# Graph attention: edge scores and their maximum per node in one loop, turned squared distances as one-hots, and scatters moved under the softmax loop

### What does this kernel compute?

```python
# x: [3125, 256] after layer norm; q, k, v = x @ Wq, x @ Wk, x @ Wv, as [N, 8, 32]
score = (q[dst] * k[src]).sum(-1) * 32 ** -0.5         # [E, 8]
best = segment_max(score, dst, N)                      # the maximum per node and head
p = exp(score - best[dst])
attended = segment_sum(p[..., None] * v[src], dst, N) / (segment_sum(p, dst, N) + 1e-8)
```

### What was edited?

`edge_scores` and the call of `segment_max` for this layer are replaced by one function, `score_max`, that does both in one loop over the steps: the scores are two to three steps ahead of the maximum. The f32 one-hots of VectorE are gone here: ScalarE makes the squared distances in bf16 once, TensorE turns them, and ScalarE makes the turned one-hot as relu(1 - distance). The product with the keys is done in two halves of two chunks. Of the scatters, 376 (166 and 210) are issued under `softmax_sum` and 46 under the network that follows it, and `collect` stands behind that network. `segment_max` stays for another layer.

```diff
--- before
+++ after
-def edge_scores(nc, c, name, kv_table, q, rec, blk, chunks, heads, scale, scores, v_sorted):
...
+def score_max(nc, c, name, kv_table, q, rec, blk, chunks, heads, scale, scores, v_sorted, best):
+
+    steps = chunks // BATCH
+    room = 128 // BATCH
+    assert 3 * heads <= room
+    with Stage(nc, name) as s:
+        rec_s = [s.sb(f"rec_s{h}", [EC, BATCH * FIELDS]) for h in range(SLOTS)]
+        idx_s = [s.sb(f"idx_s{h}", [EC, BATCH], I32) for h in range(SLOTS)]
...
+        away = [s.sb(f"away{h}", [EC, BATCH * 128], BF16) for h in range(SLOTS)]
+        oht = [s.sb(f"oht{h}", [P, BATCH * EC]) for h in range(2)]
+        prod = [s.sb(f"prod{h}", [EC, BATCH * D]) for h in range(2)]
+        parts = [s.sb(f"parts{h}", [EC, 128], BF16) for h in range(2)]
+        turned = [s.sb(f"turned{h}", [128, EC], BF16) for h in range(2)]
+        rest = s.sb("rest", [EC, BATCH * heads])
+        top = [s.sb(f"top{h}", [P, BATCH * heads]) for h in range(2)]
+        select = s.sb("select", [128, BATCH * heads * 128], BF16)
+        ident_b = s.sb("ident_b", [EC, EC], BF16)
+        far = s.sb("far", [EC, 512], BF16)
+        ps = [s.ps(f"ps{u}", [P, heads * EC]) for u in range(2)]
+        ps_q = [s.ps(f"ps_q{h}", [EC, 2 * D]) for h in range(2)]
+        ps_t, ps_p = s.ps("ps_t", [P, 1024], BF16), s.ps("ps_p", [128, 1024], BF16)
...
+                def gather(st):
+                    pool.wait_ge(staged, 2 * st.k + 2)
+                    pool.sem_inc(go, 1)
+                    pool.wait_ge(multiplied[1], done(st, SLOTS))
+                    pool.sem_inc(go, 1)
+                    pool.wait_ge(saved[st.slot], 16 * (st.turn + 1))
+                    pool.sem_inc(go, 1)
+                    for u in range(BATCH):
+                        pool.indirect_dma_start(rows[st.slot][:].rearrange("p (u f) -> p u f", u=BATCH)[:, u, :], None, kv_table,
+                                                bass.IndirectOffsetOnAxis(ap=idx_s[st.slot][:, u:u + 1], axis=0)
+                                                ).then_inc(landed[st.slot], 16)
+                for k in range(SLOTS):
+                    gather(Step(0, k))
+                nc.gpsimd.memset(select[:], 0.0).then_inc(selects, 1)
+                for part in range(3):
+                    pool.wait_ge(selects, part + 1)
+                    view = select[:].rearrange("p (u h n) -> p u h n", u=BATCH, h=heads)
+                    nc.gpsimd.affine_select(out=view, in_=view, compare_op=ALU.not_equal, fill=1.0, base=-part * heads,
+                                            pattern=[[-room, BATCH], [-1, heads], [0, 128]],
+                                            channel_multiplier=1).then_inc(selects, 1)
+                loops = (steps - SLOTS) // SLOTS
+                with pool.Fori(1, loops) as i:
+                    for r in range(SLOTS):
+                        gather(Step(i, r))
+                for k in range(loops * SLOTS, steps):
+                    gather(Step(k // SLOTS, k % SLOTS))
+
...
+                def make(st):
+                    act.wait_ge(staged, 2 * st.k + 2)
+                    act.wait_ge(peaks[BATCH - 1], done(st, SLOTS))
+                    for u in range(BATCH):
+                        ins = nc.scalar.activation(away[st.slot][:, u * 128:u * 128 + P], c["iota"][:, 0:P], ACT.Square,
+                                                   bias=rec_s[st.slot][:, u * FIELDS + 1:u * FIELDS + 2], scale=-1.0)
+                    ins.then_inc(aways, 1)
+
+                def unveil(st):
+
+                    act.wait_ge(swung, done(st))
+                    act.wait_ge(spread[1], done(st, 2))
+                    at = st.slot % 2 * 512
+                    nc.scalar.activation(oht[st.slot % 2][:], ps_t[:, at:at + 512], ACT.Relu, bias=c["ones"][0:P, 0:1],
+                                         scale=-1.0).then_inc(opened, 1)
+
+                def keep(st):
+                    act.wait_ge(flipped, done(st))
+                    act.wait_ge(peaks[BATCH - 1], done(st, 2))
+                    at = st.slot % 2 * 512
+                    nc.scalar.copy(turned[st.slot % 2][:], ps_p[:, at:at + EC]).then_inc(kept, 1)
+
+                def store(st):
+                    act.wait_ge(scored, done(st))
+                    nc.scalar.copy(scores[:, st.chunks(heads)], val_s[st.slot][:]).then_inc(stored, 1)
+
+                def body(st):
+                    with_ahead(st, 3, steps, make)
+                    with_ahead(st, 3, steps, unveil)
+                    with_ahead(st, 1, steps, keep)
+                    store(st)
+                    with_ahead(st, 6, steps, stage)
+
...
+                def multiply(st, h):
+                    dve.wait_ge(spread[h], done(st))
+                    if h == 0:
+                        dve.wait_ge(landed[st.slot], 16 * BATCH * (st.turn + 1))
+                        dve.wait_ge(scored, done(st, 2))
+                    V.scalar_tensor_tensor(prod[st.slot % 2][:, h * 2 * D:(h + 1) * 2 * D].rearrange("p (u f) -> p u f", u=2),
+                                           ps_q[h][:].rearrange("p (u f) -> p u f", u=2), float(scale),
+                                           keys(st, h), ALU.mult, ALU.mult).then_inc(multiplied[h], 1)
+
+                def total(st):
+                    dve.wait_ge(multiplied[0], done(st))
+                    dve.wait_ge(multiplied[1], done(st))
+                    dve.wait_ge(stored, done(st, SLOTS))
+                    dve.wait_ge(split, done(st, SLOTS))
+                    V.tensor_reduce(val_s[st.slot][:], prod[st.slot % 2][:].rearrange("p (h d) -> p h d", h=BATCH * heads),
+                                    AX.X, ALU.add).then_inc(scored, 1)
+
+                def cut(st, n):
+
+                    val = val_s[st.slot][:].rearrange("p (u h) -> p u h", u=BATCH)
+                    left = rest[:].rearrange("p (u h) -> p u h", u=BATCH)
+                    out = parts[st.slot % 2][:].rearrange("p (u r) -> p u r", u=BATCH)
+                    part = [out[:, :, k * heads:(k + 1) * heads] for k in range(3)]
+                    if n == 0:
+                        dve.wait_ge(scored, done(st))
+                        dve.wait_ge(flipped, done(st, 2))
+                        V.tensor_copy(part[0], val).then_inc(splits, 1)
+                        return
+                    dve.wait_ge(splits, 3 * st.k + n)
+                    if n == 1:
+                        dve.wait_ge(split, done(st, 1))
+                        V.tensor_tensor(left, val, part[0], ALU.subtract).then_inc(splits, 1)
+                    elif n == 2:
+                        V.tensor_copy(part[1], left).then_inc(splits, 1)
+                    else:
+                        V.tensor_tensor(part[2], left, part[1], ALU.subtract).then_inc(split, 1)
+
+                def reduce(st, u):
+                    dve.wait_ge(peaks[u], done(st))
+                    if u == 0:
+                        dve.wait_ge(merged, done(st, 2))
+                    V.tensor_reduce(top[st.slot % 2][:, u * heads:(u + 1) * heads], ps[u % 2][:].rearrange("p (h e) -> p h e", e=EC),
+                                    AX.X, ALU.max).then_inc(reduced[u], 1)
+
+                def merge(st, u, b):
+                    dve.wait_ge(reduced[u], done(st))
+                    if u == 0:
+                        dve.wait_ge(merged, done(st, 1))
+                    else:
+                        dve.wait_ge(merges, (BATCH - 1) * st.k + u)
+                    to = best[:, bass.ds(b * heads, heads)]
+                    V.tensor_tensor(to, to, top[st.slot % 2][:, u * heads:(u + 1) * heads], ALU.max
+                                    ).then_inc(merged if u == BATCH - 1 else merges, 1)
+
+                def body(st):
+                    tiles = tiles_of(nc, dve, mybir.EngineType.DVE, blk, st)
+                    reduce(st, 0)
+                    with_ahead(st, 2, steps, lambda x: multiply(x, 1))
+                    reduce(st, 1)
+                    merge(st, 0, tiles[0])
+                    with_ahead(st, 2, steps, total)
+                    reduce(st, 2)
+                    merge(st, 1, tiles[1])
+                    with_ahead(st, 2, steps, lambda x: cut(x, 0))
+                    reduce(st, 3)
+                    merge(st, 2, tiles[2])
+                    with_ahead(st, 2, steps, lambda x: cut(x, 1))
+                    with_ahead(st, 3, steps, lambda x: multiply(x, 0))
+                    with_ahead(st, 2, steps, lambda x: cut(x, 2))
+                    merge(st, 3, tiles[3])
+                    with_ahead(st, 2, steps, lambda x: cut(x, 3))
+
...
+                def swing(st):
+                    pe.wait_ge(aways, done(st))
+                    pe.wait_ge(opened, done(st, 2))
+                    for u in range(BATCH):
+                        at = st.slot % 2 * 512 + u * EC
+                        ins = nc.tensor.transpose(ps_t[:, at:at + EC], away[st.slot][:, u * 128:u * 128 + P], ident_b[:])
```

(170 more changed lines are left out.)

### What does the profiler show before the change?

One profiled execution on the slowest core, in us unless ns is written; L12 is line 12 of the kernel. 1 busy time (PEld: TensorE's weight loads), 2 busy tenths in 40 slices (PEclk: granted clock), 3 DMA queues, 4 the chain that ended last, 5 costly groups with the idle time before them and its releaser, 6 DMA issues. The chain is left out here.

```text
span 7794.9 us, 103122 instructions
## 1 busy us (share of the span) xinstructions
PE 5235.1 (67%) x23864; PEld 3827.8 (49%) x23865; DVE 4223.4 (54%) x13812; ACT 1334.9 (17%) x4629; POOL 3334.1 (43%) x3531
## 2 busy tenths in 40 slices
PE   5775557966658779887798555693444336667965
PEld 3113335644545557755687334473333333446954
DVE  7895553066679989963211555315444332366632
ACT  0000002121113322222122100322001001232211
POOL 3717771037777730000112677004775772372013
PEclk6886777988889999967799777695555555676578
DMA  0003332349950003310354333101212111000035
GB/s 27 2 4 101 105 103 57 100 144 314 313 175 2 2 19 126 125 42 12 132 189 161 108 105 104 23 0 42 53 52 30 26 26 18 15 8 3 0 119 177
DMA packets 326954, 616.46 MB, mean 79 GB/s; under 512 B 93790, under 2 KB 211387, under 8 KB 316560
## 3 DMA queue, kind: packets, MB, share of 16 engines
q0 software_dynamic: 149360, 314.71, 15.5%
q1 hardware_dynamic: 177036, 299.40, 11.4%
q10 hardware_dynamic: 404, 0.59, 0.0%
HBM read 505.74 MB, written 108.70 MB: 79 GB/s over the span
## 5 line engine op out<-in xcount | busy, mean ns | idle before, releaser
L685 PE MATMUL sum_ps<-sum_rows,sum_oh 128*125 128x257 f32 (+1 forms) x1760 | 646.1, 531 | 514.9 <-DMA sum_rows<-z,sum_idx_s 240.0
L685 PEld LDWEIGHTS sum_ps<-sum_rows,sum_oh 128*125 128x125 f32 x1760 | 438.5, 261 | 721.7 <-issue 449.1
L972 DVE TENSOR_REDUCE max_top<-max_ps 125x8 f32<-125x1024 f32 (+1 forms) x720 | 726.2, 1009 | 42.4 <-PE max_ps L1030 32.3
L1026 PE MATMUL max_ps<-max_far,max_away 128*125 128x512 bf16 x1160 | 513.0, 442 | 242.3 <-DVE max_top L972 171.4
L585 POOL DMA_INDIRECT sum3a_rows<-z,sum3a_idx_s x440 | 416.9, 947 | 587.4 <-ACT sum3a_rec_s L571 454.2
L2170 POOL MEMSET disp_upto<- 125x125 f32 x3 | 0.6, 203 | 1426.3 <-ACTq L2167 1426.3
L247 POOL DMA_INDIRECT sorted_by_src<-graph_by_src_records,graph_by_src_row x416 | 430.5, 1035 | 386.0 <-POOLq L61 148.3
L1030 PEld LDWEIGHTS max_ps<-max_turned,max_select 128*125 128x125 bf16 x4640 | 485.7, 150 | 109.8 <-issue 30.0
L585 POOL DMA_INDIRECT scores_rows<-kv,scores_idx_s x440 | 417.7, 949 | 191.8 <-issue 124.6
L585 POOL DMA_INDIRECT sum3b_rows<-z2t,sum3b_idx_s x440 | 416.2, 946 | 189.7 <-issue 127.7
L1030 PE MATMUL max_ps<-max_turned,max_select 128*125 128x128 bf16 x4640 | 494.7, 234 | 0.0
(11 more groups left out here) (628 smaller groups left out, 11555.4 us busy)
## 6 DMA issues: line engine op xcount, KB each, us to landing
net1r_w<-in_L_ffn_W SPq DMA_DIRECT2D x64, 1024.0 KB
v_sorted<-scores_rows SPq DMA_DIRECT2D x110, 512.0 KB, 5.5
att_rows<-v_sorted SPq DMA_DIRECT2D x110, 512.0 KB
net_w<-in_L_ffn_W SPq DMA_DIRECT2D x60, 512.0 KB
net_w<-in_L_ffn_w SPq DMA_DIRECT2D x16, 1024.0 KB
out<-net1r_y SPq DMA_DIRECT2D x32, 256.0 KB, 6.4
out<-net_y SPq DMA_DIRECT2D x28, 256.0 KB, 4.0
sum_rows<-y,sum_idx_s POOLq DMA_INDIRECT x440
```

The source lines that it names most:

```text
L685: ins = nc.tensor.matmul(ps[st.slot % 2][:, u * 512:u * 512 + wide], oh[st.slot][:, u * 128:u * 128 + P], rows[st.slot][:, u * wide:(u + 1 ...
L972: nc.vector.tensor_reduce(top[st.slot % 2][:, u * heads:(u + 1) * heads], ps[u % 2][:].rearrange("p (h e) -> p h e", e=EC), AX.X, ALU.max) ...
L1026: nc.tensor.matmul(ps[u % 2][:, bank * 512:(bank + 1) * 512], away[st.slot][:, u * 128:u * 128 + P], far[:], start=True, stop=False, skip_ ...
```

### How fast was the old version?

| | |
|---|---|
| median of 3 runs | 7781.09 us (7780.2 to 7792.99) |
| the profiled execution | 7797.98 us, its span 7794.9 us |
| mean granted TensorE clock | 0.753 of full speed |
| busy: TensorE, VectorE, GpSimd, ScalarE | 67%, 54%, 43%, 17% |

### What was predicted before the run?

VectorE was to bound the merged loop at 8.0 us a step, 920 us in place of 1200 with start and drain; 7781 - 280 + 12 for scatters = 7513 us. Predicted 7510 us, between 7440 and 7630 us.

### What happened to the run time?

Change in run time: -2.5%.

The changed kernel takes 7591.45 us (median of 4 runs, 7581.38 to 7598.7) against 7780.65 us, a ratio of 0.9752 with a 95% interval of 0.9735 to 0.9769: 189 us faster. The forecast was 7510 us (7513 by the sum, 268 us less than 7781). The time lies in the stated range; the gain is 0.7 of the 268 us.

What follows compares the result with a forecast made beforehand.

Steps and rivals of the forecast that it cites:

- 7513 by the sum: Whole kernel: 7781 us, less 280 us for merging the loops, plus 12 us for the scatters, gives 7513 us.
- The time lies in the stated range: Whole kernel: between 7440 and 7630 us, with a chance of 0.92 of being faster by over 0.2%.
- that VectorE would set the pace: Merged loop: VectorE needs 8.0 us a step, against 7.0 TensorE, 5.2 DMA and 5 GpSimd issues.
- 7.0 us a step at full clock: Merged loop, TensorE: 4.4 us for the maximum, 2.1 for the queries, some 0.5 for the bf16 turns.
- the way to a slower kernel: Merged loop at 1.2 GHz: TensorE 14.0 us a step, loop 1540 us, kernel about 8160 us; chance of slower 0.06.
- The 0.5 us for the turns: Merged loop, TensorE: the bf16 turns take some 0.5 us a step, an estimate.
- Moving the one-hots off VectorE: Merged loop: the f32 one-hots leave VectorE for ScalarE, which has room; no cost was given.
- 8.0 us a step, and 920 us for the merged stage: Scores and maximum merged: 110 steps take 880 us, about 40 us more makes 920 in place of 1200.
- the term for the operations: Merged loop, VectorE: 5.5 us for the maximum, about 1.3 for the product's halves, about 1.2 for the sum: 8.0 us.
- 40 us for start and drain: Merged stage: the start, with 16 gathers ahead of building the selection matrix, and the drain add about 40 us.
- 12 us for a softmax stage that ends with its scatters: Softmax loop of 475 us: 376 scatters at 1.27 us are 478 us of GpSimd, adding about 12 us.
- The collecting transfer: Moved behind the network: it only moves, with no gain or cost in the sum.

### Why the prediction held in direction and range, and where its gain was too large

**The main cause: two loops with different limits became one.** The change made the kernel 189 us faster (7780.65 to 7591.45 us). Before, a loop of 569 us waited for gathers, with the DMA engines 95% and VectorE 67% busy, and a stretch of 631 us was bound by VectorE at 97% with idle DMA. Merged they take 966 us, VectorE busy 88% of it, the DMA engines 58%. That the merged loop is the cause, and not the move of the scatters, was run: with the scatters moved and the two loops kept, the kernel took 7812 us, 22 us more than the kernel before measured beside it (7790 us), and the stretch of the maximum stayed at 631 us. The merge without the move of the one-hots is worth about half (an estimate): with the one-hots on VectorE again in the merged loop the kernel was still 102 us faster than the kernel before (7688 against 7790 us). One-hots taken off VectorE in the two loops were not run. The prediction had this mechanism, and that VectorE would set the pace. The Trainium skill (Perfetto Trace Analysis, Optimization Strategy) says that where the most-contended engine changes over time, interleaving the regimes may help; the trace agrees, 1200 us against 966.

**TensorE: under VectorE as forecast, with its own sum too high.** The prediction put TensorE at 7.0 us a step at full clock, under VectorE, and named a fall to the lower level of 1.2 GHz for the whole loop as the way to a slower kernel. TensorE was busy 6.7 us a step, and most of its idle time ended with a reduction of VectorE. The granted clock of 0.92 lies between the two levels, so the loop ran at 1.2 GHz for part of the time, about a sixth (an estimate from 0.92 and the levels), and it did not cost it the pace. At 0.98, with the tile numbers read later, TensorE was busy 6.3 us a step: 7.0 was 0.7 us too high. The 0.5 us for the turns, which the prediction took from no row, measured 0.4 us (38.9 us in 98 steps).

**Moving the one-hots off VectorE: worth about 1.05 us a step, as assumed.** The prediction let the one-hots go from VectorE to ScalarE at no cost. With them, 1.1 us a step, on VectorE again, at a place where nobody waits for them, a step grew from 7.67 to 8.72 us and the kernel from 7526 to 7628 us. With them at the end of a step the kernel took 7688 us; there TensorE waited 2 us a step for them as well, and the granted clock was 0.85. Which of the two made the further 60 us was not separated.

**The step that failed: 8.0 us a step, and 920 us for the merged stage.** Measured were 8.41 us a step and 966 us with the start. The prediction added VectorE's operations (the maximum, the product, the sum) and took them to follow each other as closely as in the loop of the maximum. They do; but the new order reads the step's four tile numbers into registers ahead of the first reduction, where the loop before had issued a reduction first and read them beneath it. VectorE then had nothing queued: 73.7 us idle ahead of reductions in 94 steps, 0.78 us a step, where the loop before had 8.3 us. With that one line moved behind the first reduction the step took 7.67 us, the stage 885 us and the kernel 7526 us. So a term of 0.74 us for the reading was missing, and the term for the operations was itself 0.3 us too high (7.67, not 8.0): it added whole rows, 1.3 us for the two halves of the product and 1.2 us for the sum, where from start to start they take 1.20 and 1.13 us, and the step has four small operations that cut the scores in parts where the loop of the maximum has five. The rest, 40 us for start and drain, was right: the first reduction for the maximum starts 39 us after the stage does (1694.4 to 1733.7 us).

**The scatters: mechanism right, size twice that.** The prediction charged 12 us for a softmax stage that ends with its scatters. It cost 26 us (475.7 to 501.8 us; 2 of them are VectorE's, whose work ended 477 us after the start of the stage), as the 376 scatters fill 2660.4 to 3154.6 us, 1.31 us each and not 1.27, and 7.6 us more pass from the end of the last one's row to the next stage (in the kernel before, 1 us passed from the end of VectorE's last operation). By the code GpSimd waits there for its last scatters, but the data is not what takes these 7.6 us: the DMA engines move the last packets ahead of 3155.7 us and are idle for the rest (the last two columns are the DMA share and GB/s).

```profile
3155.20:3155.70 0.50, 0.00 (x0) 0.00 (x0) 0.00 (x0) 0.00 (x0) 0.00 (x0) 0.50 0.07 4
...
3156.20:3162.00 5.80, 0.00 (x0) 0.00 (x0) 0.00 (x0) 0.00 (x0) 0.00 (x0) 0.50 0.00 0
```

What fills the 6 us is not shown. VectorE's busy time in this stage is 446 us against 444. With 25 scatters moved on under the network the stage took 481 us and the kernel 7566 us. The Trainium skill (Perfetto Trace Analysis, DMA Instruction — SWDGE (GPSIMD)) says that the profiled end of such a transfer is the end of its descriptor generation and not of the data; the trace agrees: packets still move between 3155.2 and 3155.7 us, after the last such row has ended (3154.6 us).

**The collecting transfer** was said only to move. It did: some 9 us less ahead of the softmax stage, 6 us more behind the network.

Of the missing 79 us (268 forecast, 189 measured), 46 us are in the merged stage and 14 us in the scatters' tail; the collecting transfer gave some 3 us back. The remaining 22 us are in how it is counted: the stages are those of one execution of each kernel, 211 us apart, and the one of the kernel before took 7797.98 us, 17 us above its median, that of the kernel after 7586.58 us, 5 us below. What varies from execution to execution was not tried; a stretch that the change doesn't touch took between 942 and 968 us.

### What carries over to other kernels?

Where two loops over the same data are bound by different engines, add up what each engine needs for both in one step: the merged loop takes the largest sum, and work moved off that engine is gained in full as long as no other engine's sum is larger (here 1.1 us of one-hots a step, moved to ScalarE, were worth 100 us). Then look in the trace for idle time of that engine that no other engine ends: here a read into registers at the top of the loop body cost 0.74 us a step, and almost nothing once a long operation was issued ahead of it. Work put under another stage is free only while it ends before that stage does, with what follows its last issue (7.6 us here); measure its issues, and leave a margin.

### What did the runs show of the hardware?

Reading four 32-bit numbers from on-chip memory into VectorE's registers cost 0.74 us a step (8.41 against 7.67 us) where nothing was queued ahead of it, 0.65 us of it idle time of VectorE that no other engine ended, and nearly nothing (8.1 us in 102 steps) behind a reduction of 1.2 us. The Trainium skill (Runtime: NRT & Kernel Launch, Instruction fetch mechanics) gives about 200 ns per register for a load, written of loads by the runtime. By it four would take 0.8 us (an estimate), near the 0.74 us here.

TensorE's granted clock did not follow the sum of its waits. In the merged stage it was 0.92 with the register reads exposed, 0.98 once they were covered, 0.85 with one-hots at the end of a step and 0.98 with them in the middle. TensorE's waits, 1800 to 2550 us, in this order (us in total, times, the longest):

```profile
PE scores_ps L1197 <- DVE scores_top L1121: 155.0, 146, 2.5
...
PE scores_ps L1197 <- DVE scores_top L1121: 142.0, 194, 1.6
...
PE scores_ps_t L1182 <- DVE scores_oh L601: 157.4, 80, 2.5
...
PE scores_ps L1206 <- DVE scores_top L1127: 217.8, 170, 1.6
```

The kernel that waited most, 217.8 us, kept its clock. The two with falls to the lower level of 1.2 GHz are those whose longest single wait was 2.5 us; it was 1.6 us in the others. That is how these four runs lie; what decides was not tested. At 0.85 the products of 128x512 took 460 ns on average, at 0.98 399 and 397 ns.
